# Masked adjacency aggregation: three negatives buffers, sums of negatives behind their own chunk, row groups of 14, 13 and 13

**Trace summary.** How to read it: one execution, slowest core, us unless ns; L and a number is a source line. 1 busy time by engine, 2 the same in 40 slices (tenths; PEclk the granted TensorE clock), 3 DMA queues, 4 the chain that set the end, 5 groups by cost and what they waited for, 6 DMA issues and landing times.

```text
span 290.4 us, 10372 instructions
## 1 busy us (share of the span) xinstructions
PE 244.6 (84%) x4736; PEld 234.9 (81%) x4736; DVE 257.4 (89%) x248; ACT 206.8 (71%) x185; POOL 206.6 (71%) x99
## 2 busy tenths in 40 slices
PE   2407978699999999799993999989897989999980
PEld 0007978699999999789993999989796989999980
DVE  0999999999999999999984999989897999999913
ACT  3586889999586588876664686767699636878830
POOL 7039578858899999945889299976745267676730
PEclk9999989599999999979998699999998999999995
DMA  7999999999999999999999999999989899999402
GB/s 202 423 402 409 417 418 416 422 374 329 421 419 415 417 420 418 415 420 417 419 421 421 416 419 419 417 418 418 414 326 366 282 392 419 413 409 408 193 2 91
DMA packets 18060, 109.30 MB, mean 376 GB/s; under 512 B 1392, under 2 KB 1472, under 8 KB 18000
## 3 DMA queue, kind: packets, MB, share of 16 engines
q1 hardware_dynamic: 17216, 105.90, 90.5%
q10 hardware_dynamic: 752, 2.66, 2.3%
q0 software_dynamic: 48, 0.08, 0.1%
HBM read 105.89 MB, written 2.62 MB: 374 GB/s over the span
## 4 chain that ended last, share of the span: by engine, by line
PE 35%; DVE 28%; DMA 19%; POOL 9%; issue 8%; SPq 0%; DVEq 0%; POOLq 0%
DMA a_ring<-adj_t 17%; DVE m_ring L530 16%; PE ps L393 14%; PE ps L395 13%; POOL neg L271 6%; PE ps L415 6%; DVE out_sb L556 3%; DVE stats L491 3%; POOL x_sb L258 2%; DMA x_sb<-x 2%; DVE out_sb L478 1%; POOL h_full L256 1%; DVE ps L515 1%; PE ps L405 1%; DVE rem_m L522 1%
## 5 line engine op out<-in xcount | busy, mean ns | idle before, releaser
L530 DVE SCALAR_TENSOR_TENSOR m_ring<-ps,label_col,a_ring 128x1920 bf16<-128x1920 uint8 (+1 forms) x117 | 221.1, 1946 | 12.8 <-DMA a_ring<-adj_t 11.0
L393 PE MATMUL ps<-h_sb,m_ring 128*128 128x129 f16 x1560 | 199.3, 225 | 30.4 <-DVE m_ring L530 12.9
L337 ACT ACTIVATE junk<-a_ring 128x3840 uint8<-128x3840 uint16 (+3 forms) x60 | 174.5, 2908 | 61.4 <-DMA a_ring<-adj_t 56.6
L271 POOL TENSOR_SCALAR neg<-a_ring 128x3840 bf16<-128x3840 f32 (+1 forms) x57 | 168.6, 2966 | 58.7 <-PE ps L415 58.7
L395 PE MATMUL ps<-h_sb,m_ring 128*128 128x128 f16 x1560 | 199.2, 227 | 0.0
L393 PEld LDWEIGHTS ps<-h_sb,m_ring 128*128 128x128 bf16 x1560 | 156.6, 101 | 35.1 <-issue 20.4
L395 PEld LDWEIGHTS ps<-h_sb,m_ring 128*128 128x128 bf16 x1560 | 155.3, 100 | 1.3 <-issue 1.1
L415 PE MATMUL ps<-h_sb,neg 128*128 128x1 f16 x1520 | 46.4, 163 | 0.6 <-issue 0.4
L415 PEld LDWEIGHTS ps<-h_sb,neg 128*128 128x128 bf16 x1520 | 44.2, 96 | 0.9 <-issue 0.8
L321 ACT ACTIVATE h_full<-x_sb,shift,rstd 128x128 f32<-128x128 f32 x40 | 15.8, 479 | 3.3 <-issue 2.1
L248 POOL CAST h_sb<-h_full 128x1280 f16<-128x1280 f32 x4 | 5.0, 1260 | 13.1 <-ACT h_full L321 13.1
(11 more groups left out here) (57 smaller groups left out, 49.5 us busy)
## 6 DMA issues: line engine op xcount, KB each, us to landing
a_ring<-adj_t SPq DMA_DIRECT2D x38, 1920.0 KB, 15.3
a_ring<-adj_t SPq DMA_DIRECT2D x19, 1160.0 KB, 8.4
x_sb<-x SPq DMA_DIRECT2D x4, 640.0 KB, 16.2
h_full<-h ACTq DMA_DIRECT2D x4, 640.0 KB, 9.1
a_ring<-adj_t SPq DMA_DIRECT2D x2, 960.0 KB, 13.3
result<-out_sb SPq DMA_DIRECT2D x2, 960.0 KB, 14.9
result<-out_sb SPq DMA_DIRECT2D x1, 640.0 KB, 3.3
a_ring<-adj_t SPq DMA_DIRECT2D x1, 580.0 KB, 6.2
```

Of the source, the lines that this page charges most:

```text
L271: nc.gpsimd.tensor_scalar(neg[:, n % 2, 0:nb, 0:w], a_ring[:, q % SLOTS, 0:nb, 0:w], 0.0, -BIG, ALU.min, ALU.max).then_inc(neg_made, 1)
L337: nc.scalar.activation(junk[k % 2][:, 0:nb * w].rearrange("p (b i) -> p b i", i=w), a_u16[:, q % SLOTS, 0:nb, 0:2 * w:2], ACT.Copy, accum_ ...
L393: nc.tensor.matmul(acc(k, 0, W1), m, h_sb[:, b, 0:W1], start=(b == 0 and k % PER_BANK == 0), stop=False, skip_group_check=True)
L530: nc.vector.scalar_tensor_tensor(m_ring[:, at % MR, 0:WIDTH[g]], label_row[g], label_col[:, b:b + 1], a_ring[:, q % SLOTS, b % 2, 0:WIDTH[ ...
```

**Old kernel.**

| what | value |
|---|---|
| time, median of 3 runs (lowest to highest) | 291.27 us (289.29 to 291.39) |
| the profiled execution: its time, its span | 292.26 us, 290.4 us |
| busy: TensorE / VectorE / ScalarE / GpSimd | 244.6 / 257.4 / 206.8 / 206.6 us |
| read from HBM | 105.89 MB, 374 GB/s over the span |
| mean granted TensorE clock | 0.947 |
| chain that ended last: PE / DVE / DMA / POOL / issue | 35% / 28% / 19% / 9% / 8% |

**Reference program.**

```python
h = jnp.maximum(_layernorm(x, axis=-1), 0.0)
adj = A * (y @ y.T)                       # y is one-hot: keep edges between equal labels
row_l1 = jnp.maximum(jnp.sum(jnp.abs(adj), axis=1, keepdims=True), 1e-12)
support = (adj / row_l1) @ h
out = x + 0.9 * support + 0.1 * h0
```

**Change tried.**

`neg` has three buffers; TensorE sums a chunk's negatives directly behind the masked sums of the same chunk; the row groups are 14, 13 and 13 blocks; the remainder's matmuls stay behind chunk 17 in the first group and stand behind chunk 3 in the other two.

```diff
-    GROUP = [15, 15, 10]
+    GROUP = [14, 13, 13]
...
+    NEGS = 3
...
-        neg = sb("neg", [P, 2, 2, GW], BF16)
+        neg = sb("neg", [P, NEGS, 2, GW], BF16)
...
                 pool.wait_ge(a_loaded[q % SLOTS], 16 * (q // SLOTS + 1))
-                if n >= 2:
-                    pool.wait_ge(neg_used, n - 1)
-                nc.gpsimd.tensor_scalar(neg[:, n % 2, 0:nb, 0:w], a_ring[:, q % SLOTS, 0:nb, 0:w], 0.0, -BIG,
+                if n >= NEGS:
+                    pool.wait_ge(neg_used, n - NEGS + 1)
+                nc.gpsimd.tensor_scalar(neg[:, n % NEGS, 0:nb, 0:w], a_ring[:, q % SLOTS, 0:nb, 0:w], 0.0, -BIG,
                                         ALU.min, ALU.max).then_inc(neg_made, 1)
...
-                        mm = nc.tensor.matmul(ps[:, 0, SIGN_COL:SIGN_COL + 1], neg[:, n % 2, s, k * P:(k + 1) * P],
+                        mm = nc.tensor.matmul(ps[:, 0, SIGN_COL:SIGN_COL + 1], neg[:, n % NEGS, s, k * P:(k + 1) * P],
...
                 for c in range(CHUNKS):
                     for b in blocks_of(c):
                         sum_block(g, b)
-                    if c == CHUNKS - 3:
+                    if c == (17 if g == 0 else 3):
                         sum_remainder(g)
-                    if c > 0 and not sign_on_act(g, c - 1):
-                        sum_negatives(g, c - 1)
+                    if not sign_on_act(g, c):
+                        sum_negatives(g, c)
```

**Forecast.** TensorE's lag was taken to hold up the loads through GpSimd's buffers and to delay the end; -4.3 us of closing wait, -5.5 us of load time and +1.8 us for the wider last group gave -8.0 us: 283 us, range 277 to 290.

**Effect.** Slower: a run takes 0.94% more time than it did.

The changed kernel takes 293.2 us (median of 7 runs, 291.84 to 293.64) against 290.64 us before (289.29 to 291.39): ratio 1.0094, interval 1.0066 to 1.0122. It is slower by about 1%; a gain of 8 us had been forecast. The profiled execution took 292.86 us with a span of 291.1 us. (The profiled execution of the kernel before, 292.26 us, was 1.6 us above its median, so the two spans differ by less than the medians do.)

What follows compares the result with a forecast made beforehand.

Steps and rivals of the forecast that it cites:

- a gain of 8 us: Whole kernel: -4.3 - 5.5 + 1.8 = -8.0 us; faster by over 1% was given 0.80.
- The dip of the loads at the switch to the last group: Slices 30 to 33: loads at 326, 366, 282, 392 GB/s, under 418, a loss of 5.3 us.
- 5.5 of 7.6 us of lost load time: Slices 9, 10 and 30 to 33: GpSimd running ahead and slots freed earlier win back 5.5 us.
- The 2.3 us of slices 9 and 10: Early loads: 374 and 329 GB/s against 418, counted as 2.3 us of lost load time.
- GpSimd's 58.7 us of waiting: GpSimd's wait for TensorE to return one of two negatives buffers; through it TensorE's lag reaches the loads.
- the closing wait: End of the last group: VectorE's 5.9 us wait for the last sums, of which 4.3 us go.
- 3.64 us against 3.78 us of load: Last group, 13 blocks: TensorE's time a chunk against the chunk's load time, so TensorE can follow the masks.
- the 1.6 us: End of the last group: time taken for the last block's sums, left of the 5.9 us wait.
- The 13 rows: End: the last group finishes 13 rows, not 10, at 0.27 us each, costing 0.8 us.
- 1.0 forecast: End: the last group's store grows from 640 to 832 KB, 3.3 to 4.3 us.
- The strongest way to slower: TensorE, without lag, stalls behind GpSimd; late masks and lower clock, near 297 us; slower given 0.08.
- -2.5 us for the end: End: 4.3 us less closing wait, against 1.8 us more for the wider group's rows and store.

**Why the prediction was wrong.**

**The main cause is a collision between GpSimd and VectorE at about 30 us, let in by the third negatives buffer.** The prediction reckoned that GpSimd would run ahead and free slots earlier, and put what its running ahead could disturb at nothing. Two waits that keep GpSimd's third and fourth passes off VectorE's short steps took the changed kernel from 293.2 to 289.1 us. The third buffer alone took the kernel before from 290.6 to 294.6 us, and with the same two waits it took 290.1 us. Before, GpSimd stood still from 30.0 to 33.4 us because its two buffers were full, and the variance steps happened to run in that gap. With three buffers it works on, and each of two steps of 0.2 us takes 3.1 us, as long as one pass of GpSimd. Two things wait behind them. VectorE's own masks of the next chunks do, and two reloads of the ring waited 7.8 and 4.9 us for these masks. So does a chain that leads back to GpSimd itself: variance, affine constants, ScalarE's part of h, GpSimd's split of it, and only then GpSimd's next pass over the adjacency, for which the next reload waited 7.4 us. These three reloads were issued 3.8 to 4.3 us later than before (40.68, 46.02 and 53.83 us against 36.85, 41.98 and 49.49), and then the loads ran dry: 230 GB/s in slice 8 of 40, 422 before.

The Trainium skill, "SBUF — State Buffer", section "Who interferes with whom", has the mechanism: a VectorE instruction with two SBUF inputs contends with a GpSimd instruction that reads SBUF, and the one that starts second blocks fully. The traces agree: the blocked steps last 3.08 and 3.12 us beside passes of 3.2 us, and 0.19 to 0.22 us without one. The same section lets tensor_scalar contend too when it runs in a mode with two ports; with the third buffer alone such a step took 3.25 us in place of 0.18.

**The collision is 4.1 of the 10.2 us between the 283 us forecast and the 293.2 us measured.** Without it the change gains 1.5 us (289.1 against 290.6 us), and 6.1 us of the forecast are still missing. The next three points say where.

**The dip of the loads at the switch to the last group went, but not by the buffer, and it was worth less than forecast.** The prediction counted 5.5 of 7.6 us of lost load time as won, and gave as reasons that GpSimd runs ahead, that slots come free earlier and that the last group meets deeper loads. Against 418 GB/s slices 17 to 36 lost 5.5 us before and 0.5 us after. It is the groups that do this: with the groups of 14, 13 and 13 alone the kernel before lost 1.0 us there, and with the third buffer alone, its collision taken out, it lost 5.6 us. Why the groups do it was not tried. The 2.3 us of slices 9 and 10 were not won with the new groups (2.4 us lost there with the collision out, 2.1 with the groups alone).

The prediction also took a microsecond of load time for a microsecond of time. The groups alone took 288.8 us, 0.5% (0.3 to 0.7%) under the kernel before, or 1.8 us for 4.5 us of load time. VectorE's timeline of the kernel before gives a reason:

```profile
224.86 51.59 DVE L530 SCALAR_TENSOR_TENSOR m_ring<-ps,label_col,a_ring 128x1160 bf16<-128x1160 uint8 x37
```

It made its last 37 masks without once waiting for a load, so that behind the dip the masks set the pace and not the loads. With the groups alone the last mask ended 2.3 us earlier (274.1 against 276.45 us). That this is all of the difference is argued from the trace and not shown by a run of its own.

**GpSimd's 58.7 us of waiting were not on the path.** The prediction took TensorE's lag to reach the loads through this wait. It fell to 3.9 us and nothing came of it. Without its collision the third buffer is worth nothing: it cut the wait to 26.0 us, and the time was 290.1 us against 290.5. The changed kernel without its collision is no faster than the groups alone (289.1 and 288.8 us), so buffer, order and early remainder together give nothing. SyncE's own waits before a reload show why, first before, then in the changed kernel:

```profile
SPq L196 <- POOL neg L271: 216.5, 53, 12.6
...
SPq L198 <- DVE m_ring L530: 13.0, 9, 5.0
```

```profile
SPq L197 <- POOL neg L272: 98.4, 23, 13.2
SPq L197 <- ACT junk L338: 64.0, 22, 4.5
SPq L199 <- DVE m_ring L531: 59.6, 33, 7.8
...
SPq L197 <- ACT junk L347: 2.0, 1, 2.0
```

Where GpSimd no longer comes last, ScalarE and VectorE do. For the three of them together SyncE waited 229.5 us before and 224.0 us after, and in most of the span the loads ran at 418 GB/s all along: a wait for a slot cost nothing while other loads were still on their way.

**At the end the mechanism was right and the size wrong.** The prediction let the closing wait fall from 5.9 to 1.6 us, since a chunk of the last group costs TensorE 3.64 us against 3.78 us of load. Both figures came true: the loads ran at 417 GB/s from 232 to 260 us, and the chain of waits of the changed kernel shows the chunks 3.64 us apart:

```profile
268.54 0.63 PE ps L416 x26
...
272.18 0.63 PE ps L416 x26
```

But 0.14 us a chunk is 2.8 us over 20 chunks, and TensorE began the last group behind: it waits 3.3 us until VectorE has read the sums of the group before, and starts at 206.95 us. It has not caught up at the end, and the wait is 3.5 us. With the collision out and most of the negatives' sums left out of the last group the wait fell from 3.75 to 1.8 us and the time by 2.25 us. So the 1.6 us, which no row of the prediction gave, were a fair floor for a TensorE that keeps up, which it does not. Two more terms: the masks end 1.75 us later than before (278.2 against 276.45 us), and 2.6 us earlier than before with the collision out (273.8 us). In both, the last three masks take 1.1 us more, 1.78 us each in place of 1.40; this was not counted at all. The 13 rows cost 0.77 us more (3.44 against 2.67; 0.8 forecast), and from the store's issue to the end of the span it is 5.1 us against 4.6 (1.0 forecast, 0.5 found).

**The strongest way to slower was the wrong one.** It had TensorE stand still behind GpSimd, with late masks and a lower clock, and named 297 us for it without a row. That wait is 5.6 us in all, and 7.0 us in the kernel with GpSimd held off the short steps, which is 4.1 us faster. The mean granted clock was 0.961, not below the 0.947 before.

The sum, in spans of the profiled executions: +4.5 us of lost load time early, -5.0 us late, +2.2 us as the remainder up to the last mask (which ends 1.75 us later), -1.0 us from the last mask to the end, +0.7 us in all (291.1 against 290.4). Forecast were -5.5 us for the loads and -2.5 us for the end.

**What to carry to other kernels.**

Before an engine is given a buffer so that it need not wait, look at what the other engines do in the time in which it stood still: here VectorE's short steps with two SBUF inputs ran at full speed in such gaps, and closing the one at 30 us cost 4 us. Where a long stream of GpSimd work runs beside a chain of short VectorE steps, each step can cost up to a whole GpSimd pass; hold the stream back for that stretch, which cost nothing here (290.1 against 290.5 us). A big total of waits on an engine off the path (58.7 us) is no gain to be had, and lost load time is not time lost where nothing waits for the loads (4.5 us of it won gave 1.8 us). A margin of 4% between two streams (3.64 and 3.78 us) makes up at most 2.8 us in 20 chunks.

**What the runs showed that was not expected.**

The short steps are not slowed a little; they are blocked one by one, so that their number counts and not their size: steps on 128x30 elements lost 2.9 us each. A step that starts late in a pass loses only what is left of it: the first step of the affine constants took 1.02 us before (35.80 to 36.82 us, beside a pass that ended at 36.77 us) and 0.19 us in the changed kernel. The kernel before has a long collision too: its check of the one-hot labels, on 128x640 elements with both inputs in SBUF, took 3.96 us at 46.1 us beside GpSimd's pass from 46.0 to 49.4 us, and 0.81 us in the changed kernel. There it began 0.03 us ahead of GpSimd's pass, and the pass took 3.82 us in place of about 3.2: in these rows the one that starts second waits, whichever engine it is.

At the end of the changed kernel the loads run at about half their rate for about 5 us, the last 2 of them at 151 GB/s. Windows of 2 us (stretch, length, busy time of each engine, granted clock, DMA share, GB/s), first the changed kernel, then before:

```profile
268.00:270.00 2.00, 2.00 (x53) 2.00 (x51) 1.81 (x2) 1.12 (x3) 1.01 (x2) 1.00 0.55 229
270.00:272.00 2.00, 2.00 (x38) 2.00 (x36) 2.00 (x2) 2.00 (x2) 1.98 (x1) 1.00 0.52 209
```

```profile
270.00:272.00 2.00, 2.00 (x50) 2.00 (x47) 2.00 (x2) 1.75 (x2) 1.20 (x2) 1.00 0.82 328
272.00:274.00 2.00, 2.00 (x49) 2.00 (x47) 1.93 (x3) 1.65 (x1) 1.32 (x2) 1.00 0.18 74
```

A share near one half can be read as about half of the 16 DMA engines still at work and the others done; these rows do not tell the engines apart, so that is not shown. Both kernels have such a tail, the changed one a longer one. It hardly holds the last masks back: VectorE's waits for a load in that stretch are 0.19 us (at 269.17 us) and 0.18 us (at 272.91 us), and its last three masks run on without one. Why the loads slow down was not tried and stays open.
